# Gated Flamingo block: the sum of the folded squares moves ahead of the crossed product

**Trace summary.** How to read it: one execution, slowest core, us unless ns; L and a number is a source line. 1 busy time by engine, 2 the same in 40 slices (tenths; PEclk the granted TensorE clock), 3 DMA queues, 4 the chain that set the end, 5 groups by cost and what they waited for, 6 DMA issues and landing times.

```text
span 3642.0 us, 119989 instructions
## 1 busy us (share of the span) xinstructions
PE 3339.8 (92%) x45750; PEld 2755.4 (76%) x45750; DVE 3073.9 (84%) x4961; ACT 1968.5 (54%) x3751; POOL 2753.1 (76%) x1892
## 2 busy tenths in 40 slices
PE   4776899998899998899998999998999998999997
PEld 3565688887788887788887788887788887788876
DVE  4887799996899995899996899995999995999985
ACT  1333566554556664565564566654565664556653
POOL 2333888884888884888884888884888884988882
PEclk9777999999999999999999999999999999999999
DMA  1000000000000000000000000000000000000000
GB/s 40 8 7 28 12 12 10 8 9 27 13 11 10 8 9 27 13 10 11 7 9 28 15 8 10 7 9 28 15 8 10 7 9 29 15 7 10 10 7 27
DMA packets 147824, 50.15 MB, mean 14 GB/s; under 512 B 124828, under 2 KB 146208, under 8 KB 146976
## 3 DMA queue, kind: packets, MB, share of 16 engines
q1 hardware_dynamic: 147744, 48.93, 5.3%
HBM read 21.75 MB, written 2.10 MB: 7 GB/s over the span
## 4 chain that ended last, share of the span: by engine, by line
PE 63%; DVE 13%; ACT 12%; issue 7%; POOL 3%; DVEq 1%; SPq 0%; DMA 0%; POOLq 0%; ACTq 0%
PE banks L629 43%; PE banks L763 10%; PE banks L752 7%; DVE t L1093 6%; ACT prob L542 6%; ACT sq L538 5%; PE banks L683 1%; DVE x_l L1000 1%; PE banks L727 1%; DVE x_nm L987 1%; POOL wqkv_lo L409 1%; PE banks L873 1%; PE banks L726 1%; DVE banks L1084 0%; DVE xf L1109 0%
## 5 line engine op out<-in xcount | busy, mean ns | idle before, releaser
L425 POOL TENSOR_TENSOR rinv<-rinv,neghalf 128x16 f32<-128x16 f32 x384 | 1123.5, 2926 | 31.9
L534 ACT ACTIVATE sq<-banks 128x512 f32<-128x512 f32 x384 | 229.7, 598 | 975.8 <-PE banks L629 975.8
L435 POOL TENSOR_TENSOR qk<-t,rinv 128x1024 f32<-128x1024 f32 x384 | 731.4, 1905 | 30.1
L629 PE MATMUL banks<-wqkv_hi,xs_hi 128*128 128x512 f32 (+1 forms) x1536 | 595.5, 388 | 41.9 <-issue 13.8
L1078 DVE TENSOR_TENSOR t<-banks,tab 128x1024 f32<-128x1024 f32 x384 | 470.4, 1225 | 137.4 <-ACT sq L538 137.3
L629 PE MATMUL banks<-wqkv_lo,xs_hi 128*128 128x512 f32 (+1 forms) x1536 | 523.1, 341 | 0.0
L629 PE MATMUL banks<-wqkv_hi,xs_lo 128*128 128x512 f32 (+1 forms) x1536 | 522.6, 340 | 0.0
L417 POOL TENSOR_TENSOR sq<-sq 128x512 f32<-128x512 f32 x384 | 491.8, 1281 | 22.0 <-ACT sq L538 16.0
L1084 DVE TENSOR_TENSOR banks<-banks,tab 128x1024 f32<-128x1024 f32 x384 | 469.8, 1224 | 0.2
L1093 DVE TENSOR_TENSOR t<-banks,t 128x1024 f32<-128x1024 f32 x384 | 467.8, 1218 | 1.0
L763 PE MATMUL banks<-ident,qk 128*128 128x128 f32 x3072 | 436.5, 280 | 16.7 <-POOL qk L435 16.7
(11 more groups left out here) (122 smaller groups left out, 6288.6 us busy)
## 6 DMA issues: line engine op xcount, KB each, us to landing
wcur<-in_L_ffn_Wqkv_dram SPq DMA_DIRECT2D x6, 1536.0 KB, 6.5
xc<-xf SPq DMA_DIRECT2D x193, 32.0 KB
xc<-xf SPq DMA_DIRECT2D x386, 15.8 KB
wide<-xf SPq DMA_DIRECT2D x48, 128.0 KB
wide<-xf SPq DMA_DIRECT2D x96, 63.0 KB
wcur<-in_L_ffn_Wo_dram SPq DMA_DIRECT2D x6, 512.0 KB, 7.6
xr<-in_x_dram SPq DMA_DIRECT2D x4, 512.0 KB, 6.8
ctxs<-in_ctx_dram SPq DMA_DIRECT2D x32, 64.0 KB, 1.8
```

The costliest lines, as they stand in the source:

```text
L425: pool.tensor_tensor(rinv[:, k, :, :], rinv[:, k, :, :], neghalf[:, :].rearrange("p (a b) -> p a b", a=2), ALU.pow).then_inc(S("a_rinv"), 1)
L435: pool.tensor_tensor(qk[:, k, :, :, :], t1[:, k, :, :, :], rinv[:, k, :, :].unsqueeze(3).to_broadcast([P, 2, HH, DH]), ALU.mult).then_inc( ...
L629: return pe.matmul(dst, a, b, start=start, stop=stop, skip_group_check=True)
```

**Old kernel.**

| What | Before |
|---|---|
| Time, median of 3 runs | 3646.42 us (3644.69 to 3646.75) |
| The profiled execution's own time | 3643.78 us |
| Its span | 3642.0 us |
| TensorE matmul busy | 3339.8 us (92%) |
| VectorE busy | 3073.9 us (84%) |
| GpSimd busy | 2753.1 us (76%) |
| ScalarE busy | 1968.5 us (54%) |
| Chain that ended last | PE 63%, DVE 13%, ACT 12%, issue 7%, POOL 3% |

**Task.**

```python
def attn_layer(x, Wqkv, qs, ksc, Wo):
    q, k, v = split(x @ Wqkv)                 # 16 heads of 64
    q = l2norm(q) * qs                        # needs the sum of squares of each head's row
    k = l2norm(k) * ksc
    q = q * cos * scale + rotate_half(q) * sin * scale   # direct + crossed product
    k = k * cos / scale + rotate_half(k) * sin / scale
    return local_attention(q, k, v) @ Wo      # window 32, softmax of 8 * q.k

for i in range(6):
    x = attn_layer(shift_tokens(x), ...) + x
    x = ffn_layer(shift_tokens(x), ...) + x   # layer norm, W1, gelu gate, W2
```

**Change tried.** In VectorE's step, the sum of squares of the unit two ahead no longer stands first. The step now ends with the sum of squares of the unit three ahead (the unit that the next step would have begun with), followed by the crossed product of the unit four ahead. The sum for unit 2 is done ahead of the steps. In the last four steps of a layer the call in `waiting` comes after both.

```diff
             def step(l, i, k, waiting):
                 s, n = 4 * i + k, l * UNITS + 4 * i + k + 1
-                if within(i, k, 2):
-                    sum_squares(l, s + 2, k % 2)
                 if within(i, k, 3):
                     direct(l, s + 3)
                 residual(l, s, 2 * i + (k - 1) // 2, Y if within(i, k, 1) else YL)
...
                 if within(i, k, 1):
                     row_max(n + 1)
                     less_max(n + 1)
+                if within(i, k, 3):
+                    sum_squares(l, s + 3, (k + 3) % 2)
                 if within(i, k, 4):
                     rotated(l, s + 4, k % 2)
                 if k in waiting:
...
                 row_max(one)
                 less_max(one)
+                sum_squares(l, 2, 0)
                 rotated(l, 3, 1)
```

**Estimate beforehand.** The prediction took TensorE to bound the steady steps (busy 345.63 of 351 us), with no gain there. Six layer ends gave 3646.4 - 7.4 = 3639.0, one more microsecond for the clock gave 3638 us, range 3629 to 3644.

**Outcome.** The edit hardly moved the run time (-0.36%).

| What | Before | After |
|---|---|---|
| Time, median of 6 runs each | 3646.59 us (3644.69 to 3649.55) | 3633.32 us (3630.69 to 3636.16) |
| The profiled execution's own time | 3643.78 us | 3630.69 us |

The ratio is 0.9964, with a 95% interval of 0.9951 to 0.9976: 13.3 us less, and by the interval at least 8.8 us less. These are the page's span, its busy times and the chain that ended last, of the kernel after. Every engine executes as many instructions as before and is busy for as long within 4 us, so that most of what is gone is waiting.

What follows compares the result with a forecast made beforehand.

Steps and rivals of the forecast that it cites:

- the steady steps gain nothing: Attention stage's steady steps: TensorE's chain of waits lacks the sum of squares, so moving its 0.66 us gains nothing.
- 0.4 had been expected: Steady steps: the crossed product starts some 0.4 us later, while the direct product ends slightly earlier than before.
- GpSimd gets its sums earlier and nothing needs them: Steady steps: GpSimd gets its sums of squares earlier, which nothing on the chain needs; no gain expected.
- the sum comes 1.24 us earlier at the end of a layer: Each layer's end: last sum of squares comes ahead of token statistics, saving 1.24 us, 7.4 us over six layers.
- The way to a slower end: VectorE's operations stretch 0.1 us beside GpSimd's fold in half of 384 steps: +19 us, about 3658 us; slower: 0.07.
- The one microsecond that was put on TensorE's clock: Stretch after each layer's end: shorter idle time may spare TensorE some lower clock (0.97 there), one more microsecond saved.

**Why the prediction was right, and which term may have been too small.**

The main cause, shown by two runs: the time comes from the end of each of the six layers. There the last sum of squares stood behind the feed-forward network's token statistics on VectorE, and GpSimd, whose chain of inverse norms, weight split and token deviations releases the token normalisation and with it TensorE, waited for it. With the sum ahead of the statistics TensorE waited 1.66 us instead of 2.94 us for the normalised tokens. With only this order changed the kernel took 3635.0 us against 3645.1 us (ratio 0.9973, 0.9964 to 0.9983); with everything but this order changed it took 3644.2 us (ratio 1.0001, 0.9991 to 1.0011).

- That the steady steps gain nothing was right. A step is bounded there by a chain through TensorE, ScalarE, the residual and the sum of the products that has neither the crossed product nor the sum of squares on it; 47 steps took 335.3 us before and 335.5 us after. VectorE's idle time ahead of the crossed product (13.3 us in a stretch of 340 us) did not become progress; it moved to the residual, whose wait for TensorE grew from 7.6 to 20.8 us. The crossed product moved by 0.22 us, where 0.4 had been expected; nothing hung on that size, as the sum of the products began 3.44 us behind ScalarE's squares in both kernels.
- That GpSimd gets its sums earlier and nothing needs them was right: its wait for the sums (29.0 us in that stretch) became a wait for the next squares (30.3 us).
- That the sum comes 1.24 us earlier at the end of a layer, and that all of it is saved, was right: 1.28 us in a layer and 7.6 us in all, where 7.4 were forecast. VectorE's wait there fell from 5.00 to 3.73 us in the layer whose timeline was read.
- The way to a slower end, that VectorE's operations stretch by 0.1 us beside GpSimd's fold, did not happen. GpSimd's fold took 1281 ns on average before and 1282 after, the crossed product 1225 and 1215, the direct product 1224 and 1233, the sum of the products 1218 and 1218. The price put on it was 19 us, which from 3638 makes 3657 and not the 3658 that stood there. The Trainium skill, page "SBUF — State Buffer", section "Who interferes with whom", says that a VectorE instruction with at most one input in SBUF, outside its two-port modes, does not contend with GpSimd, and that on this chip a reduction does not; the crossed product reads PSUM and one table, the sum of squares is a reduction, and these durations agree.
- The one microsecond that was put on TensorE's clock may have been too small, but its size stays open. Behind the shorter wait, the stretch from the first to the second group's token normalisation took 100.2 us in six layers after and 100.5 us with only the order at the layer's end changed, against 103.0 us before. Two things speak against taking these 2.8 and 2.4 us as a settled saving. The kernel with only the steps swapped, which has the long wait of the kernel before and the same time, took 108.7 us there, so single executions scatter by more. And up to the eighth group's normalisation the four took 374.5 us before, 372.4 us after, 374.7 us with the layer's end alone and 381.8 us with the steps alone: with the layer's end alone, what the first stretch saved was lost behind it.

The clock's share can be estimated from the granted clock that is on record with every run. Its mean was 0.9663 in 23 runs of the kernel before, 0.9680 in the six after and 0.9671 in the 11 with the layer's end alone. Among the 23, the time falls by 1.6 us for each 0.001 more, by a straight line through times and clocks, so the higher clock would stand for some 2.7 us after and 1.3 us with the layer's end alone.

The forecast was 8.4 us less and the median fell by 13.3 us, with an interval of 8.8 to 17.9 us; with the order at the layer's end alone it was 10.1 us (6.2 to 13.1), which has the 8.4 us inside. The range of 3629 to 3644 us held any gain from 2.4 to 17.4 us, so that the time fell into it says less for the forecast than the 1.28 us measured at the layer's end. That the steps add anything to the layer's end is not shown. With 7.6 us of the chain and the estimate for the clock, about 3 us of the 13.3 us stay open, less than the interval's half width. The cross-attention ahead of the layers, whose instructions the change does not touch, was 5.3 us shorter in the profile after; a kernel that was no faster shows 3.9 of them, so they are counted as the scatter of single executions. How much of that is in the median stays open.

**What to carry to other kernels.**

In a steady loop, look first whether a wait is on the chain that ends the step; here it was not, and filling VectorE's and GpSimd's idle time only moved the waits. Look at the seams between stages as well: where one engine's short result releases a long chain of another, put it ahead of work that nobody waits for yet. Here the seam comes once in a layer of 64 units, and its 1.28 us were saved whole in each of six layers.

**What the runs showed of the hardware.**

What TensorE's clock does behind the seam differs between layers that run the same instructions. These are busy times of the 16 us behind the token normalisation, for two layers of the kernel before; the last three columns are the granted clock, the DMA share and GB/s.

```profile
2469.00:2485.00 16.00, 12.56 (x148) 9.23 (x148) 5.80 (x20) 7.07 (x11) 1.50 (x2) 0.89 0.03 6
3012.00:3028.00 16.00, 11.12 (x148) 8.16 (x148) 6.23 (x21) 7.07 (x11) 2.38 (x4) 1.00 0.04 10
```

The same two layers after, with the layer ahead of them in the first row:

```profile
1916.00:1932.00 16.00, 12.38 (x148) 9.45 (x148) 6.23 (x21) 6.39 (x10) 1.65 (x2) 0.89 0.01 2
2459.00:2475.00 16.00, 11.14 (x148) 8.16 (x148) 6.23 (x21) 7.08 (x11) 2.38 (x4) 1.00 0.05 12
3000.00:3016.00 16.00, 11.14 (x148) 8.16 (x148) 6.23 (x21) 7.08 (x11) 2.38 (x4) 1.00 0.05 12
```

One layer of the kernel with only the order at the layer's end changed:

```profile
1920.00:1936.00 16.00, 13.26 (x147) 10.64 (x148) 6.06 (x21) 6.39 (x10) 1.27 (x1) 0.79 0.01 2
```

Two layers of the kernel with the swap in the steps alone:

```profile
834.00:850.00 16.00, 12.76 (x143) 10.40 (x144) 4.79 (x13) 6.39 (x10) 1.56 (x2) 0.73 0.01 2
2468.00:2484.00 16.00, 12.43 (x148) 9.34 (x148) 6.00 (x21) 7.07 (x11) 1.64 (x3) 0.89 0.03 9
```

A granted clock of 1.00 is 2.4 GHz throughout; 0.89, 0.79 or 0.73 has part of the 16 us at 1.2 GHz. At 1.00 the stretch to the second group's normalisation took 16.3 us, at 0.89 it took 17.0 to 17.7 us, at 0.79 to 0.82 17.6 to 17.8 us, at 0.71 to 0.73 some 19.0 us. What went before is TensorE's wait for the normalised tokens. In each of the four kernels it was the same in all six layers within 0.02 us. In TensorE's timeline of the third layer it was 2.94 us before:

```profile
1926.43 0.66 PE L873 MATMUL banks<-ident,x_p 128*128 128x128 f32 x4 [2.94 <-DVE x_p L1198]
1927.02 1.14 PE L629 MATMUL banks<-v,probT 64*64 64x65 f32 x32
```

and 1.66 us after:

```profile
1917.57 0.65 PE L873 MATMUL banks<-ident,x_p 128*128 128x128 f32 x4 [1.66 <-DVE x_p L1199]
1918.15 0.70 PE L629 MATMUL banks<-v,probT 64*64 64x65 f32 x32
```

The 32 matmuls behind it took 1.14 us at the lower clock and 0.70 us at the higher. In the two kernels with the long wait (before, and with the steps alone) 10 of 12 layers had a granted clock below 1.00 in the 16 us, in the two with the short wait 5 of 12. The first 6 us behind the normalisation tell them apart more sharply: the clock was below 1.00 there in 10 of 12 layers with the long wait (0.52 to 0.73) and in 2 of 12 with the short one (0.73 and 0.75). In the other three of the five, all in the changed kernel, it fell only in the 10 us behind those. The Trainium skill, page "TensorE: Matmul & The Clock Gate", section "What's actually happening", says that the clock has these two levels and that it follows how busy TensorE has been; the counts agree with it. They come from one profile of each kernel, and no run changed the idle time by itself, so the size of this part is not settled.
